# DeepFM on one core: four gathered columns of the last two tiles fetched row by row by SP

## The chip, the cores and the metric

The kernel runs on one NeuronCore of a Trainium2 chip. The metric is the device time of one launch in microseconds (us). TensorE (PE in the profile) multiplies and transposes, VectorE (DVE) and ScalarE (ACT) work on elements, GpSimd (POOL) issues the gathers of table rows, and SyncE (SP) issues all other transfers. Every engine runs its own instructions in their order, and semaphores order the engines among each other.

## The reference

For each of 1024 samples there are 13 numbers `x_num` and 26 row numbers `x_cat`, one in each of 26 tables of 12500 rows. A row holds a vector of 64 values and one weight.

```python
lin  = bias + x_num @ w_num + lin_cat[fid, x_cat].sum(axis=1)
vc   = v_cat[fid, x_cat]                                  # 1024 x 26 x 64, gathered
v    = concatenate([x_num[:, :, None] * v_num, vc], axis=1)
inter = 0.5 * (v.sum(1)**2 - (v*v).sum(1)).sum(axis=1, keepdims=True)
deep = concatenate([x_num, vc.reshape(1024, -1)], axis=1)  # 13 + 26*64 wide
h = relu(deep @ W1 + b1); h = relu(h @ W2 + b2); h = relu(h @ W3 + b3)   # 1024, 512, 256 wide
return lin + inter + h @ Wo + bo
```

All is float32.

## The kernel before

The batch is cut into 8 tiles (0 to 7) of 128 samples, one sample per partition. For each tile, 26 gathers (one per field) bring one table row of 65 floats per sample into `emb[p]`; there are two such buffers and a tile uses `p = t % 2`. Two fields make a pair, 13 pairs in all, and a pair is one block of 128 columns of the deep input. Pairs are worked off in 7 groups: groups 0 to 5 hold two pairs, group 6 holds pair 12 (fields 24 and 25). In the last tile the final three pairs are groups of their own (`LAST_BLOCKS`), in the order 10, 11, 12.

TensorE turns a group (`turn_x`, L283: transposes from `emb` into `xT`, L292), after it has waited for the group's gathers. ScalarE rounds the turned group to `x_hi` (L553) and VectorE keeps the rest as `x_lo` (L694). TensorE then adds three products for each pair and half of the 1024 outputs: `x_hi` by `w1_hi` and `w1_lo` (L310), and `x_lo` by `w1_hi` (L318). So float32 accuracy comes from split operands. `layer1` (L326) asks for the next group's turn between the two halves of the present group. Layers 2 and 3 of tile t-1 are woven into tile t; those of the last tile are a tail of their own after its last group.

GpSimd (L245 to L279) issues `gather(t, p)`: one indirect DMA per field (L260), 208 in all, in the order of tiles and fields. Ahead of tile t (from 2 on), `gather_over` waits until `emb[p]` is free: tile t-2 turned, summed (`sum_done`, from `sum_halves` on VectorE, L720) and squared (`sq_done`, from `squares` on ScalarE, L569). Both stand in tile t-1, behind group 3 of that tile.

SyncE (L202 to L243) loads the weights in 18 chunks of 512 KB through four slots (`load_chunk`, L209: a chunk goes out when the chunk two ahead of it has landed and its slot has been split), then the numeric inputs, one `load_xnum` per tile. Each of these waits on `xnum_ready` until the buffer is free. VectorE splits the numbers of tile t+1 late in tile t (`split_xnum`, L652). After the last of these, SyncE waits for the result and stores it (L242).

What sets the order of the work around the change is thus written out by hand: the order of the code of each engine, and the waits above.

Of the kernel before, what the change touches and what calls it, by code (L numbers as in the profile page):

```python
# [6 lines left out]
F32R = mybir.dt.float32r  # L7
I32 = mybir.dt.int32
ALU = mybir.AluOpType
ACT = mybir.ActivationFunctionType  # L10
# [19 lines left out]

LAST_BLOCKS = BLOCKS[:GROUPS - 2] + [[k] for k in range(2 * (GROUPS - 2), KB)]
LAST_GROUPS = len(LAST_BLOCKS)
# [22 lines left out]
PIECE = 256  # L55
GATHERED = 16


def deepfm(nc, table, x_cat, x_num_rows, x_num, v_num, w_num, W1, W2, W3, vectors, out):
    with ExitStack() as ctx:  # L60
# [20 lines left out]
        wrap = sb("wrap", [P, TILES * FIELDS], I32)  # L81
        first_row = sb("first_row", [P, TILES * FIELDS], I32)
        rows = [sb(f"rows{p}", [P, FIELDS], I32) for p in range(2)]
# [39 lines left out]
        gathered_alone = [sem(f"gathered_alone{n}") for n in range(2)]  # L123
        gather_open = sem("gather_open")
        stored = sem("stored")
        first_row_ready = sem("first_row_ready")
# [47 lines left out]
        def blocks(last):  # L174
            return LAST_BLOCKS if last else BLOCKS

# [25 lines left out]
        @block.sync  # L202
        def _(sp):
            sp.dma_start(cat[:, :], x_cat).then_inc(cat_loaded, 16)

            def load_xnum(t, p):
                sp.dma_start(xnum[p][:, :], x_num[:, bass.ds(t * P, P)]).then_inc(xnum_loaded[p], 16)

            def load_chunk(j):  # L209
                if j >= IN_FLIGHT:  # L210
                    sp.wait_ge(chunk_loaded[chunk_slot(j - IN_FLIGHT)], 16 * ((j - IN_FLIGHT) // RAW_SLOTS + 1))
                if j >= RAW_SLOTS:
                    sp.wait_ge(w_lo_ready, j - RAW_SLOTS + 1)
# [10 lines left out]
                sp.dma_start(dst, src).then_inc(chunk_loaded[chunk_slot(j)], 16)  # L224

            sp.dma_start(wnum_raw, w_num).then_inc(wnum_loaded, 16)
            load_xnum(0, 0)
            for j in range(RAW_SLOTS):
                load_chunk(j)
            load_xnum(1, 1)  # L230
            for j in range(RAW_SLOTS, CHUNKS):
# [12 lines left out]

        @block.gpsimd  # L245
        def _(pool):

            pool.iota(first_row[:, :].rearrange("p (t f) -> p t f", f=FIELDS),
                      pattern=[[0, TILES], [VOCAB, FIELDS]], base=0, channel_multiplier=0).then_inc(first_row_ready, 1)
            pool.memset(ident[:, :], 0.0).then_inc(ident_zero, 1)  # L250
# [3 lines left out]

            def gather(t, p, last=False):
                pool.wait_ge(rows_ready, t + 1)
                pool.sem_inc(gather_open, 1)
                for f in range(FIELDS):
# [9 lines left out]

            def gather_over(t, p, last=False):
# [3 lines left out]
                gather(t, p, last)  # L273

            with pool.Fori(0, (TILES - 4) // 2) as i:
                for p in range(2):
                    gather_over(2 * i + p + 2, p)
            gather_over(TILES - 2, 0)
            gather_over(TILES - 1, 1, last=True)  # L279

        @block.tensor
        def _(pe):
            def turn_x(t, p, g, use, last=False):  # L283

                if last and g in (SPLIT_GROUP, SPLIT_GROUP + 1):
                    pe.wait_ge(gathered_alone[g - SPLIT_GROUP], 2 * GATHERED)
                elif last and g == LAST_GROUPS - 1:
                    pe.wait_ge(gathered[p][GROUPS - 1], 2 * GATHERED * use)
                else:
                    pe.wait_ge(gathered[p][g], 2 * len(BLOCKS[g]) * GATHERED * use)  # L290
# [22 lines left out]
            def lo_products(t, p, g, h, last=False):  # L313

                ends = blocks(last)[g][-1] == KB - 1
                pe.wait_ge(x_lo_ready, group_no(t, g) + 1)
                for n, k in enumerate(blocks(last)[g]):
                    mm = pe.matmul(acc[p][h][:, :], x_lo[slot(p, g)][:, n * P:(n + 1) * P],  # L318
                                   w1_hi[:, k, h * BANK:(h + 1) * BANK], start=False,
                                   stop=k == KB - 1)  # L320
                if ends:
# [3 lines left out]

            def layer1(t, p, g, use, first, last=False):  # L326

# [4 lines left out]
                if not late:  # L332
                    turn_x(t, p, g + 1, use, last)
                hi_products(t, p, g, 1, first, last)
                if late:
                    turn_x(t, p, g + 1, use, last)
                lo_products(t, p, g, 1, last)

            def layer1_end(t, p, use, first, last=False):

# [3 lines left out]
                lo_products(t, p, g - 1, 0, last)  # L344
                turn_x(t, p, g, use, last)
                hi_products(t, p, g - 1, 1, first, last)
# [94 lines left out]

            def tile(t, p, use, first=False, last=False):

# [13 lines left out]
                for g in range(GROUPS - 2):  # L457
                    if not first:
# [6 lines left out]
                        if g == 3:  # L465
# [3 lines left out]
                            layer3(3 * t)  # L469
                    layer1(t, p, g, use, first, last)  # L470
                if last:
                    layer1(t, p, GROUPS - 2, use, first, last)
                layer1_end(t, p, use, first, last)

            pe.wait_ge(ident_ready, 1)
            tile(0, 0, 1, first=True)
            with pe.Fori(0, (TILES - 2) // 2) as i:
                tile(2 * i + 1, 1, i + 1)
                tile(2 * i + 2, 0, i + 2)
            t, p = TILES - 1, (TILES - 1) % 2  # L480
            tile(t, p, TILES // 2, last=True)

# [53 lines left out]
        def _(act):  # L536
# [34 lines left out]

            def tile(t, p, first=False, last=False):
                def split_chunks(n):
# [34 lines left out]
            tile(TILES - 2, 0)  # L608
            t, p = TILES - 1, (TILES - 1) % 2
            tile(t, p, last=True)  # L610

# [18 lines left out]
        def _(dve):  # L630
            def row_numbers(a, b, out, done, n):


                dve.tensor_scalar(wrap[:, a:b], cat[:, a:b], 0.0, float(VOCAB), ALU.is_lt,
                                  ALU.mult).then_inc(rows_step, 1)
# [3 lines left out]
                dve.wait_ge(rows_step, 2 * n + 2)  # L639
                dve.scalar_tensor_tensor(out=out, in0=cat[:, a:b], scalar=0.0, in1=first_row[:, a:b],  # L640
                                         op0=ALU.max, op1=ALU.add).then_inc(done, 1)

            def split_wnum():
# [153 lines left out]
            dve.wait_ge(cat_loaded, 16)  # L797
            dve.wait_ge(first_row_ready, 1)
            row_numbers(0, FIELDS, rows[0][:, :], rows_ready, 0)
# [99 lines left out]
```

## Time and profile before

| | |
|---|---|
| time, median of 3 runs | 285.53 us (285.41 to 285.93) |
| the profiled execution | 285.81 us |
| its span, first to last instruction | 283.6 us |
| TensorE matmuls busy | 242.0 us, 85% of the span |
| GpSimd busy | 200.0 us, 71%, of it 199.0 us in 208 gathers |
| VectorE, ScalarE busy | 123.6 us (44%), 73.3 us (26%) |
| mean granted TensorE clock | 0.982 of full speed |

The sums and instants below are those of the profiled execution. GpSimd's busy share is less than its load: each gather is followed by an idle time of 0.3 us, of which the profile says that the engine waited for nothing. TensorE's 85% is a share of a span that holds a start of some 9 us and a tail without gathers.

### The profile page before, as it was taken

To read this page: it belongs to the slowest core of one execution; us is meant where nothing else is said; L and a number is where in the kernel's file an instruction comes from. 1 tells how busy PE (TensorE), PEld (TensorE's weight loads), DVE (VectorE), ACT (ScalarE), POOL (GpSimd) and SP (SyncE) were. 2 spreads that over 40 slices of the span, in tenths; PEclk is the share of its full clock that TensorE was granted. 3 is DMA by queue.
4 is the path that set the end of the run, shared out by engine and by line. 5 is a ranking of instruction groups with operands and counts; after the bars stand their busy time and mean duration, and the time that the engine had idled before them with its cause. 6 is when DMAs were issued, how large, how long until landed. Compare 5 with 4: busy or idle time off the path is not lost. (4 is left out here: it accounts for less than half of the span.)

```text
span 283.6 us, 3423 instructions
## 1 busy us (share of the span) xinstructions
PE 242.0 (85%) x1168; PEld 190.8 (67%) x1168; DVE 123.6 (44%) x306; ACT 73.3 (26%) x128; POOL 200.0 (71%) x215
## 2 busy tenths in 40 slices
PE   0349888989899879979799879989799979998996
PEld 0237546767788658857687658858588858876785
DVE  1957666538422624125332525126231434325653
ACT  3545554222121213022121313013030402113151
POOL 4777777777777777777777777777777777777400
PEclk9987999999999999999999999999899999999999
DMA  6779888363234333333234332333333332333200
GB/s 214 210 248 254 239 251 233 27 110 29 32 27 28 28 29 34 26 26 28 33 27 27 26 27 34 26 27 27 26 27 27 26 28 26 26 29 27 21 0 3
DMA packets 11881, 18.38 MB, mean 65 GB/s; under 512 B 4096, under 2 KB 5504, under 8 KB 11872
## 3 DMA queue, kind: packets, MB, share of 16 engines
q0 software_dynamic: 6656, 6.94, 29.1%
q1 hardware_dynamic: 5216, 11.33, 12.0%
q8 instruction: 5, 0.08, 0.1%
q14 instruction: 4, 0.03, 0.1%
HBM read 18.25 MB, written 0.00 MB: 64 GB/s over the span
## 5 line engine op out<-in xcount | busy, mean ns | idle before, releaser
L260 POOL DMA_INDIRECT emb<-in_table,rows x208 | 199.0, 957 | 65.7 <-issue 61.6
L310 PE MATMUL acc<-w_hi,x_hi 128*128 128x512 f32 x208 | 88.7, 426 | 0.0
L310 PE MATMUL acc<-w_lo,x_hi 128*128 128x512 f32 x208 | 83.4, 401 | 0.0
L318 PE MATMUL acc<-w_hi,x_lo 128*128 128x512 f32 x208 | 67.2, 403 | 1.7 <-DVE x_lo L694 1.7
L694 DVE TENSOR_TENSOR x_lo<-xT,x_hi 128x256 fp32r<-128x256 f32 (+1 forms) x57 | 22.7, 399 | 93.4 <-ACT x_hi L553 93.4
L553 ACT ACTIVATE x_hi<-xT 128x256 fp32r<-128x256 f32 (+1 forms) x57 | 20.8, 365 | 151.9 <-PE xT L292 151.6
L292 PE MATMUL xT<-ident,emb 128*128 128x128 f32 x104 | 23.0, 296 | 36.6 <-DMA emb<-in_table,rows 36.1
L318 PEld LDWEIGHTS acc<-w_hi,x_lo 128*128 128x128 f32 x208 | 39.5, 192 | 12.4 <-DVE x_lo L694 3.8
L310 PEld LDWEIGHTS acc<-w_hi,x_hi 128*128 128x128 f32 x208 | 40.6, 195 | 8.9 <-ACT x_hi L553 1.6
L292 PEld LDWEIGHTS xT<-ident,emb 128*128 128x128 f32 x104 | 12.6, 145 | 50.2 <-DMA emb<-in_table,rows 36.1
L310 PEld LDWEIGHTS acc<-w_lo,x_hi 128*128 128x128 f32 x208 | 40.5, 195 | 6.2
L682 DVE TENSOR_TENSOR w_lo<-raw,w_hi 128x256 fp32r<-128x256 f32 x72 | 25.7, 420 | 9.2 <-ACT w_hi L539 9.2
L713 DVE TENSOR_REDUCE pair_sum<-emb 128x130 f32<-128x1690 f32 (+1 forms) x8 | 26.1, 3259 | 0.0
L372 PE MATMUL Z<-w_hi,hT_hi 128*128 128x512 f32 x56 | 22.6, 404 | 0.4 <-DVE w_lo L682 0.4
L539 ACT ACTIVATE w_hi<-raw 128x1024 fp32r<-128x1024 f32 x18 | 19.0, 1057 | 15.0 <-DMA raw<-in_W 14.9
L373 PE MATMUL Z<-w_lo,hT_hi 128*128 128x512 f32 x56 | 21.9, 391 | 0.0
L708 DVE SCALAR_TENSOR_TENSOR hT_lo<-hT,hT_hi 128x512 fp32r<-128x512 f32 x14 | 9.7, 692 | 15.2 <-ACT hT_hi L565 15.2
L378 PE MATMUL Z<-w_hi,hT_lo 128*128 128x512 f32 x56 | 16.2, 390 | 0.0
L565 ACT ACTIVATE hT_hi<-hT 128x512 fp32r<-128x512 f32 x14 | 8.4, 599 | 18.2 <-PE hT L386 9.7
L569 ACT ACTIVATE raw<-emb 128x1664 f32<-128x1664 f32 x8 | 12.7, 1588 | 0.0
L372 PEld LDWEIGHTS Z<-w_hi,hT_hi 128*128 128x128 f32 x56 | 10.5, 188 | 2.8 <-issue 0.8
L378 PEld LDWEIGHTS Z<-w_hi,hT_lo 128*128 128x128 f32 x56 | 10.5, 188 | 2.3
(92 smaller groups left out, 176.2 us busy)
## 6 DMA issues: line engine op xcount, KB each, us to landing
raw<-in_W SPq DMA_DIRECT2D x18, 512.0 KB, 4.7
emb<-in_table,rows POOLq DMA_INDIRECT x208, 3.3
emb<-in_w_num SPq DMA_DIRECT2D x1, 504.8 KB, 4.1
raw<-in_v_num SPq DMA_DIRECT2D x1, 416.0 KB, 3.5
xnum<-in_x_num SPq DMA_DIRECT2D x8, 48.0 KB, 2.9
vectors_all<-in_vectors SPq DMA_DIRECT2D x1, 384.0 KB, 6.0
cat<-in_x_cat SPq DMA_DIRECT2D x1, 104.0 KB, 2.0
raw<-in_x_num_rows SPq DMA_DIRECT2D x1, 52.0 KB, 4.7
```

Of the source, the lines that this page charges most:

```text
L260: pool.indirect_dma_start(emb[p][:, f * ROW:(f + 1) * ROW], None, table, bass.IndirectOffsetOnAxis(ap=rows[p][:, f:f + 1], axis=0),).then_ ...
L292: mm = pe.transpose(xT[slot(p, g)][:, n * P:(n + 1) * P], pairs(p, k, k + 1)[:, 0, 1:1 + P], ident[:, :])
L310: pe.matmul(acc[p][h][:, :], x_hi[slot(p, g)][:, n * P:(n + 1) * P], w[:, k, h * BANK:(h + 1) * BANK], start=False, stop=False)
L318: mm = pe.matmul(acc[p][h][:, :], x_lo[slot(p, g)][:, n * P:(n + 1) * P], w1_hi[:, k, h * BANK:(h + 1) * BANK], start=False, stop=k == KB - 1)
L372: pe.matmul(bank[:, 0:H2], hh, w2_hi[:, k, :], start=(k == 0), stop=False)
L373: pe.matmul(bank[:, 0:H2], hh, w2_lo[:, k, :], start=False, stop=False)
L378: mm = pe.matmul(bank[:, 0:H2], hT_lo[half][:, n * P:(n + 1) * P], w2_hi[:, k, :], start=False, stop=(k == H1 // P - 1))
L539: act.activation(chunk_split(j)[0], chunk_raw(j), ACT.Copy).then_inc(w_hi_ready, 1)
L553: act.activation(x_hi[s][:, 0:n], xT[s][:, 0:n], ACT.Copy).then_inc(x_hi_ready, 1)
L682: last = dve.tensor_tensor(lo[:, c:c + PIECE], chunk_raw(j)[:, c:c + PIECE], hi[:, c:c + PIECE].bitcast(F32), ALU.subtract)
L694: dve.tensor_tensor(x_lo[s][:, 0:n], xT[s][:, 0:n], x_hi[s][:, 0:n].bitcast(F32), ALU.subtract).then_inc(x_lo_ready, 1)
L713: dve.tensor_reduce(out[:, :], pairs(p, k0, k1).rearrange("b k e -> b e k"), AX_X, ALU.add).then_inc(pairs_summed, 1)
```

## The change

Fields 24 and 25 (pair 12) of tiles 6 and 7 are no longer gathered by GpSimd. Their 4 x 128 table rows are fetched by SyncE, each by a transfer of its own of 260 bytes, whose byte offset stands in a register of SyncE. The offsets are worked out by VectorE in the first tile (`row_numbers_alone`, five small instructions) and read from SBUF into registers 8 or 16 at a time. The rows land in a buffer `emb_alone`, and ScalarE copies them to their place in `emb[p]` (`bring_home`) behind group 4 of their tile. TensorE waits for that copy ahead of pair 12. In the last tile pair 12 now comes ahead of pairs 10 and 11. The tables of fields 24 and 25 are moved to the front of the table. TensorE's loop over tiles 1 to 6 covers tiles 1 to 4 now, and tiles 5 and 6 are written out.

```diff
-LAST_BLOCKS = BLOCKS[:GROUPS - 2] + [[k] for k in range(2 * (GROUPS - 2), KB)]
+LAST_BLOCKS = BLOCKS[:GROUPS - 2] + [[KB - 1]] + [[k] for k in BLOCKS[GROUPS - 2]]
...
+ALONE = [(t, f) for t in (TILES - 2, TILES - 1) for f in (FIELDS - 2, FIELDS - 1)]
+ROW_BYTES = 4 * ROW
+ALONE_OF = {t: [c for c, (u, _) in enumerate(ALONE) if u == t] for t, _ in ALONE}
+RUN = 32
...
+EARLY_CHUNKS = range(7, CHUNKS, 3)
+EARLY_ROWS = RUN // 4
+BATCH_ROWS = RUN // 2
+EARLY_BATCHES = 2
+BATCHES_BEFORE = {4: 5, 5: 11, 6: 17, 7: 23}
...
+            table_bytes = table.bitcast(U8).rearrange("n e -> (n e)")
+
+            def load_alone(n0, n1):
+
+                c, b = divmod(n0, P)
+                q, i = divmod(b, RUN)
+                found = nc.values_load_multi_w_load_instructions(
+                    rows_alone[q:q + 1, c * RUN + i:c * RUN + i + n1 - n0], engines=[mybir.EngineType.SP], min_val=0,
...
+                for j, at in enumerate(found):
+                    sp.dma_start(emb_alone[b + j:b + j + 1, c * ROW:(c + 1) * ROW].bitcast(U8),
+                                 table_bytes[bass.ds(at, ROW_BYTES)].unsqueeze(0)).then_inc(alone_loaded[c], 16)
...
+            done = 0
             for j in range(RAW_SLOTS, CHUNKS):
                 load_chunk(j)
+                if j in EARLY_CHUNKS:
+                    sp.wait_ge(rows_alone_ready, 1)
+                    load_alone(done, done + EARLY_ROWS)
+                    done += EARLY_ROWS
             sp.dma_start(vectors_all[:, :], vectors.to_broadcast((P, H2 + H3))).then_inc(vectors_loaded, 16)
+            for _ in range(EARLY_BATCHES):
+                load_alone(done, done + BATCH_ROWS)
+                done += BATCH_ROWS
             sp.wait_ge(w_lo_ready, CHUNKS)
...
-            with sp.Fori(0, (TILES - 2) // 2) as i:
-                for p in range(2):
-                    sp.wait_ge(xnum_ready, 2 * i + p + 1)
-                    load_xnum(2 * i + p + 2, p)
+
+            late = done
+            for t in range(2, TILES):
+                while t in BATCHES_BEFORE and done < late + BATCHES_BEFORE[t] * BATCH_ROWS:
+                    load_alone(done, done + BATCH_ROWS)
+                    done += BATCH_ROWS
+                sp.wait_ge(xnum_ready, t - 1)
+                load_xnum(t, t % 2)
+            while done < len(ALONE) * P:
+                load_alone(done, done + BATCH_ROWS)
+                done += BATCH_ROWS
             sp.wait_ge(y_ready, TILES)
...
-            gather_over(TILES - 2, 0)
-            gather_over(TILES - 1, 1, last=True)
+            for t in ALONE_OF:
+                gather_over(t, t % 2, FIELDS - len(ALONE_OF[t]), t == TILES - 1)
...
+                if alone and blocks(last)[g][-1] == KB - 1:
+                    pe.wait_ge(alone_home, list(ALONE_OF).index(t) + 1)
...
+            def bring_home(t, p):
+
+                cs = ALONE_OF[t]
+                for c in cs:
+                    act.wait_ge(alone_loaded[c], P * 16)
+                act.wait_ge(x_turned, group_no(t - 1, 0))
+                act.wait_ge(sum_done, t - 1)
+                act.wait_ge(sq_done, t - 1)
+                act.activation(emb[p][:, ALONE[cs[0]][1] * ROW:], emb_alone[:, cs[0] * ROW:(cs[-1] + 1) * ROW],
+                               ACT.Copy).then_inc(alone_home, 1)
...
-                for g in range(4, len(blocks(last))):
+                x_part(t, p, 4)
+                if alone:
+                    bring_home(t, p)
+                for g in range(5, len(blocks(last))):
                     x_part(t, p, g, last=last)
...
+                if g == 0:
+                    row_numbers_alone()
```

The first place is SyncE among the weight loads (`raw<-in_W`): before, each goes out as its wait ends.

```order
L224 DMA raw<-in_W 128x1024 [waits w_lo_ready,chunk_loaded0]
L224 DMA raw<-in_W 128x1024 [waits w_lo_ready,chunk_loaded1]
L224 DMA raw<-in_W 128x1024 [waits w_lo_ready,chunk_loaded2]
L224 DMA raw<-in_W 128x1024 [waits w_lo_ready,chunk_loaded3]
L224 DMA raw<-in_W 128x1024 [waits w_lo_ready,chunk_loaded0]
```

The same place after the change, where `TENSOR_LOAD` reads offsets into registers and `emb_alone<-in_table 1x260 x8` are eight row transfers.

```order
L244 DMA raw<-in_W 128x1024 [waits w_lo_ready,chunk_loaded0]
L244 DMA raw<-in_W 128x1024 [waits w_lo_ready,chunk_loaded1]
L252 TENSOR_LOAD rows_alone [waits rows_alone_ready]
L257 DMA emb_alone<-in_table 1x260 x8
L244 DMA raw<-in_W 128x1024 [waits w_lo_ready,chunk_loaded2]
L244 DMA raw<-in_W 128x1024 [waits w_lo_ready,chunk_loaded3]
L244 DMA raw<-in_W 128x1024 [waits w_lo_ready,chunk_loaded0]
L252 TENSOR_LOAD rows_alone [waits rows_alone_ready]
L257 DMA emb_alone<-in_table 1x260 x8
```

Eight rows now stand behind every third chunk from chunk 7 on, 32 in all. The other 480 stand behind the last chunk, in 30 batches of 16, with the later `load_xnum` between them.

The second place is the end of SyncE's program: before, the store of the result (`out<-y`) follows on the loop of the `load_xnum` (`xnum<-in_x_num`).

```order
L207 ISA [waits xnum_ready]
L207 DMA xnum<-in_x_num 96x128
L237 REGISTER_ALU
L237 COMPARE_AND_BRANCH
L242 DMA out<-y 128x8 [waits y_ready]
```

After the change, the last `load_xnum` (that of tile 7) and what follows it:

```order
L227 DMA xnum<-in_x_num 96x128 [waits xnum_ready]
L252 TENSOR_LOAD rows_alone
L257 DMA emb_alone<-in_table 1x260 x16
L252 TENSOR_LOAD rows_alone
L257 DMA emb_alone<-in_table 1x260 x16
L252 TENSOR_LOAD rows_alone
L257 DMA emb_alone<-in_table 1x260 x16
L252 TENSOR_LOAD rows_alone
L257 DMA emb_alone<-in_table 1x260 x16
L252 TENSOR_LOAD rows_alone
L257 DMA emb_alone<-in_table 1x260 x16
L292 DMA out<-y 128x8 [waits y_ready]
```

Five batches have come between the last `load_xnum` and the store.

The third place is TensorE in the last tile, at the turn of the first group of one pair (`xT<-ident,emb`): before it waits for gathers.

```order
L318 MATMUL acc10<-w1_hi,x_lo1 128x512
L292 MATMUL xT0<-ident,emb1 128x128 [waits gathered_alone0]
L310 MATMUL acc11<-w1_hi,x_hi1 128x512 [waits x_hi_ready]
L310 MATMUL acc11<-w1_lo,x_hi1 128x512
L310 MATMUL acc11<-w1_hi,x_hi1 128x512
```

After the change:

```order
L372 MATMUL acc10<-w1_hi,x_lo1 128x512
L346 MATMUL xT0<-ident,emb1 128x128 [waits alone_home]
L364 MATMUL acc11<-w1_hi,x_hi1 128x512 [waits x_hi_ready]
L364 MATMUL acc11<-w1_lo,x_hi1 128x512
L364 MATMUL acc11<-w1_hi,x_hi1 128x512
```

This turn waits for ScalarE's copy now, and the two turns after it wait for the gathers of fields 20 to 23, the last that GpSimd issues.

## Rows read from the trace of the kernel before

**Rows 1.** The page: costliest groups, and transfers from issue to landing.

```profile
L260 POOL DMA_INDIRECT emb<-in_table,rows x208 | 199.0, 957 | 65.7 <-issue 61.6
...
raw<-in_W SPq DMA_DIRECT2D x18, 512.0 KB, 4.7
emb<-in_table,rows POOLq DMA_INDIRECT x208, 3.3
...
xnum<-in_x_num SPq DMA_DIRECT2D x8, 48.0 KB, 2.9
```

**Rows 2.** Timeline of GpSimd, start and length in us: gathers 0, 8, 35, 52, 179, 207.

```profile
4.35 1.10 POOL L260 DMA_INDIRECT emb<-in_table,rows  x1 [2.57 <-DVE rows L640]
...
15.01 0.95 POOL L260 DMA_INDIRECT emb<-in_table,rows  x1 [0.30 <-issue]
...
50.05 1.08 POOL L260 DMA_INDIRECT emb<-in_table,rows  x1 [0.30 <-issue]
...
71.62 0.95 POOL L260 DMA_INDIRECT emb<-in_table,rows  x1 [0.30 <-issue]
...
230.47 0.95 POOL L260 DMA_INDIRECT emb<-in_table,rows  x1 [0.30 <-issue]
...
265.51 0.95 POOL L260 DMA_INDIRECT emb<-in_table,rows  x1 [0.30 <-issue]
```

**Rows 3.** Timeline of TensorE around turns (L292) of tiles 6 and 7.

```profile
233.76 0.44 PE L292 MATMUL xT<-ident,emb 128*128 128x128 f32 x2 [1.77 <-DMA emb<-in_table,rows]
...
236.81 0.27 PE L292 MATMUL xT<-ident,emb 128*128 128x128 f32 x1
...
250.71 0.61 PE L318 MATMUL acc<-w_hi,x_lo 128*128 128x512 f32 x2
251.44 0.44 PE L292 MATMUL xT<-ident,emb 128*128 128x128 f32 x2
...
256.39 0.44 PE L292 MATMUL xT<-ident,emb 128*128 128x128 f32 x2 [1.29 <-DMA emb<-in_table,rows]
...
260.67 0.61 PE L318 MATMUL acc<-w_hi,x_lo 128*128 128x512 f32 x2
261.37 0.44 PE L292 MATMUL xT<-ident,emb 128*128 128x128 f32 x2
...
264.40 0.27 PE L292 MATMUL xT<-ident,emb 128*128 128x128 f32 x1
...
267.86 0.39 PE L318 MATMUL acc<-w_hi,x_lo 128*128 128x512 f32 x1
268.86 0.33 PE L292 MATMUL xT<-ident,emb 128*128 128x128 f32 x1 [0.61 <-DMA emb<-in_table,rows]
```

**Rows 4.** SyncE's issues by line (ns min/median/max) and in its timeline.

```profile
L207 SPq DMA_DIRECT2D xnum<-in_x_num x8: 317/330/431, 1.7 to 172.3; - x8
L207 SPq FUSED_REGOPS  x6: 46/46/52, 58.1 to 172.2; - x6
L207 SPq MOVE xnum<-in_x_num x6: 29/29/29, 58.2 to 172.2; - x6
...
L224 SPq DMA_DIRECT2D raw<-in_W x18: 327/328/432, 2.1 to 43.1; - x18
...
33.79 0.38 SPq L224 DMA_DIRECT2D raw<-in_W  x1
...
58.29 0.88 SPq L207 DMA_DIRECT2D xnum<-in_x_num  x2
```

**Rows 5.** Timelines: VectorE, TensorE (tile 1) and ScalarE (tile 7).

```profile
67.34 0.15 DVE L720 TENSOR_TENSOR emb_sum<-pair_sum 128x1 f32<-128x1 f32 x1
...
62.58 0.44 PE L292 MATMUL xT<-ident,emb 128*128 128x128 f32 x2 [0.78 <-DMA emb<-in_table,rows]
...
261.84 0.38 ACT L553 ACTIVATE x_hi<-xT 128x256 fp32r<-128x256 f32 x1 [3.02 <-PE xT L292]
```

More of the change, by code:

```diff
@@ L8 @@
 I32 = mybir.dt.int32
+U8 = mybir.dt.uint8
 ALU = mybir.AluOpType
@@ L56, with deepfm @@
 GATHERED = 16
-def deepfm(nc, table, x_cat, x_num_rows, x_num, v_num, w_num, W1, W2, W3, vectors, out):
+ALONE = [(t, f) for t in (TILES - 2, TILES - 1) for f in (FIELDS - 2, FIELDS - 1)]
+ROW_BYTES = 4 * ROW
+ALONE_OF = {t: [c for c, (u, _) in enumerate(ALONE) if u == t] for t, _ in ALONE}
+RUN = 32
+RUNS = P // RUN
+ALONE_FIELDS = sorted({f for _, f in ALONE})
+GATHERED_FIELDS = FIELDS - len(ALONE_FIELDS)
+EARLY_CHUNKS = range(7, CHUNKS, 3)
[3 more added lines that the diff above has]
+BATCHES_BEFORE = {4: 5, 5: 11, 6: 17, 7: 23}
+def deepfm(nc, table, x_cat, x_cat_alone, x_num_rows, x_num, v_num, w_num, W1, W2, W3, vectors, out):
     with ExitStack() as ctx:
@@ L124, in deepfm @@
         gather_open = sem("gather_open")
+        cat_alone_loaded = sem("cat_alone_loaded")
+        alone_step = sem("alone_step")
+        rows_alone_ready = sem("rows_alone_ready")
+        alone_loaded = [sem(f"alone_loaded{c}") for c in range(len(ALONE))]
+        alone_home = sem("alone_home")
         stored = sem("stored")
@@ L224, in load_chunk @@
                 sp.dma_start(dst, src).then_inc(chunk_loaded[chunk_slot(j)], 16)
+            table_bytes = table.bitcast(U8).rearrange("n e -> (n e)")
[4 more added lines that the diff above has]
+                    rows_alone[q:q + 1, c * RUN + i:c * RUN + i + n1 - n0], engines=[mybir.EngineType.SP], min_val=0,
+                    max_val=(len(ALONE_FIELDS) * VOCAB - 1) * ROW_BYTES,
+                    skip_runtime_bounds_check_because="VectorE clamps the row numbers")[1]
+                for j, at in enumerate(found):
+                    sp.dma_start(emb_alone[b + j:b + j + 1, c * ROW:(c + 1) * ROW].bitcast(U8),
+                                 table_bytes[bass.ds(at, ROW_BYTES)].unsqueeze(0)).then_inc(alone_loaded[c], 16)
             sp.dma_start(wnum_raw, w_num).then_inc(wnum_loaded, 16)
@@ L253, in _, with gather @@
                                pattern=[[-1, P]], channel_multiplier=1).then_inc(ident_ready, 1)
-            def gather(t, p, last=False):
+            def gather(t, p, fields=FIELDS, last=False):
                 pool.wait_ge(rows_ready, t + 1)
                 pool.sem_inc(gather_open, 1)
-                for f in range(FIELDS):
+                for f in range(fields):
                     g, n = divmod(f, 4)
@@ L267, in _, with gather_over @@
             gather(1, 1)
-            def gather_over(t, p, last=False):
+            def gather_over(t, p, fields=FIELDS, last=False):
                 pool.wait_ge(x_turned, group_no(t - 1, 0))
@@ L272, in gather_over @@
                 pool.wait_ge(sq_done, t - 1)
-                gather(t, p, last)
+                gather(t, p, fields, last)
             with pool.Fori(0, (TILES - 4) // 2) as i:
@@ L313, in lo_products @@
             def lo_products(t, p, g, h, last=False):
-                ends = blocks(last)[g][-1] == KB - 1
+                ends = g == len(blocks(last)) - 1
                 pe.wait_ge(x_lo_ready, group_no(t, g) + 1)
@@ L319, in lo_products @@
                                    w1_hi[:, k, h * BANK:(h + 1) * BANK], start=False,
-                                   stop=k == KB - 1)
+                                   stop=ends and k == blocks(last)[g][-1])
                 if ends:
@@ L324, in lo_products, with layer1 @@
                     mm.then_inc(x_used, 1)
-            def layer1(t, p, g, use, first, last=False):
+            def layer1(t, p, g, use, first, last=False, alone=0):
                 late = first and g in LATE_TURNS
@@ L332, in layer1, with layer1_end @@
                 if not late:
-                    turn_x(t, p, g + 1, use, last)
+                    turn_x(t, p, g + 1, use, last, alone)
                 hi_products(t, p, g, 1, first, last)
                 if late:
-                    turn_x(t, p, g + 1, use, last)
+                    turn_x(t, p, g + 1, use, last, alone)
                 lo_products(t, p, g, 1, last)
-            def layer1_end(t, p, use, first, last=False):
+            def layer1_end(t, p, use, first, last=False, alone=0):
                 g = len(blocks(last)) - 1
@@ L344, in layer1_end @@
                 lo_products(t, p, g - 1, 0, last)
-                turn_x(t, p, g, use, last)
+                turn_x(t, p, g, use, last, alone)
                 hi_products(t, p, g - 1, 1, first, last)
@@ L440, in tail_l3_lo, with tile @@
                 return mm
-            def tile(t, p, use, first=False, last=False):
+            def tile(t, p, use, first=False, last=False, alone=0):
                 if first:
@@ L469, in tile @@
                             layer3(3 * t)
-                    layer1(t, p, g, use, first, last)
+                    layer1(t, p, g, use, first, last, alone)
                 if last:
-                    layer1(t, p, GROUPS - 2, use, first, last)
-                layer1_end(t, p, use, first, last)
+                    layer1(t, p, GROUPS - 2, use, first, last, alone)
+                layer1_end(t, p, use, first, last, alone)
             pe.wait_ge(ident_ready, 1)
             tile(0, 0, 1, first=True)
-            with pe.Fori(0, (TILES - 2) // 2) as i:
+            with pe.Fori(0, (TILES - 4) // 2) as i:
                 tile(2 * i + 1, 1, i + 1)
                 tile(2 * i + 2, 0, i + 2)
+            tile(TILES - 3, 1, TILES // 2 - 1)
+            tile(TILES - 2, 0, TILES // 2, alone=len(ALONE_OF[TILES - 2]))
             t, p = TILES - 1, (TILES - 1) % 2
-            tile(t, p, TILES // 2, last=True)
+            tile(t, p, TILES // 2, last=True, alone=len(ALONE_OF[t]))
             half_k, quarter = H1 // P // 2, H2 // 2
@@ L570, in squares, with tile @@
                                ACT.Square, accum_out=emb_sq[:, :]).then_inc(sq_done, 1)
-            def tile(t, p, first=False, last=False):
+            def bring_home(t, p):
[7 more added lines that the diff above has]
+                               ACT.Copy).then_inc(alone_home, 1)
+            def tile(t, p, first=False, last=False, alone=False):
                 def split_chunks(n):
@@ L607, in _ @@
                     tile(2 * i + 2 + p, p)
-            tile(TILES - 2, 0)
+            tile(TILES - 2, 0, alone=True)
             t, p = TILES - 1, (TILES - 1) % 2
-            tile(t, p, last=True)
+            tile(t, p, last=True, alone=True)
             def tail_hi(turned, bank, hi, done):
```

51 lines of the change are left out of this document (39 added, 12 removed).

## The prediction

> **What bounds the kernel now.** I read the page's costliest groups first, then GpSimd's timeline, then TensorE's timeline of the last two tiles, and last SyncE's issues, because the change turns that idle queue into a busy one.
>
> GpSimd never stops. Each gather takes 0.95 us and the next starts 0.30 us later [rows 1, 2]. From gather 52 (the first of tile 2, at 71.62) to gather 207 (the last, at 265.51) there are 155 steps in 193.89 us, 1.251 us each, with no longer gap at a tile's edge. A gather lands 3.3 us after its issue [rows 1]. So at first sight the 208 gathers are the path, and four fewer are worth 5.0 us.
>
> TensorE shows that this is too much. In tiles 6 and 7 it hardly waits either [rows 3]. The reader should know how a wait looks there. A matmul of 512 columns is shown 0.39 us long, but the next starts 0.23 us after it (two of them together take 0.61). So the idle time in brackets is some 0.16 short of the true wait, and a wait under 0.16 has no bracket. The group 5 of tile 6 (fields 20 to 23) is turned at 233.76 after a wait; gather 179, its last, went out at 230.47, and 3.3 later is 233.77 [rows 2, 3]. Pair 12 of tile 6, at 236.81, waits for nothing. From there to the end these turns of tile 7 wait for gathers:
>
> - group 2 at 251.44: the matmul before it started at 250.94, so 0.50 - 0.23 = 0.27;
> - group 3 at 256.39: 1.29 + 0.17 = 1.46;
> - group 4 at 261.37: 0.47 - 0.23 = 0.24;
> - pair 12 at 268.86: 1.00 - 0.23 = 0.77.
>
> The sum is 2.74 us. All else from 233.76 on is TensorE's own work or the tail behind it. Earlier gathers can give back 2.74 and no more.
>
> **The change part by part.** *GpSimd.* Tile 6 has two gathers fewer, so each gather of tile 7 is 2 x 1.251 = 2.50 us earlier; pair 12 of tile 7 needs none. Are the four waits all gone? TensorE would turn group 3 at 256.39 - 0.27 - 1.46 = 254.66 and its gathers land at 256.39 - 2.50 = 253.9. Group 4: wanted at 259.40, landed at 258.9. The last gather (field 23) goes out at 260.5 and lands at 263.8, wanted at 268.86 - 2.74 = 266.1. All in time, group 4 by 0.5. Up to gather 179 nothing moves, so 233.76 stays. Gain: 2.74.
>
> *TensorE* does the same matmuls. *ScalarE* copies 130 columns twice; the 256-column copy takes 0.38 us [rows 5], so less than that, in a queue idle for 3.02 us ahead of its next work. *VectorE* has five small instructions more in tile 0, some 1 us, where the weights are late anyway. I take these at nothing.
>
> *SyncE's pace* decides. It must issue 512 row transfers, and the last two columns must be home when the last tile turns pair 12. Before, that turn stood at 264.40 (pair 10); 1.97 earlier it is 262.4. Less a copy of 0.4 the rows must have landed by 262.0, so with the 2.9 us that a load of numbers takes [rows 1] the last must be out by 259.1.
>
> Price of one row. The nearest row is a load of numbers with its offset in a register: 317 to 342 ns, with a MOVE of 29 ns ahead of it that belongs to it [rows 4]. Two such loads, with one MOVE and one FUSED_REGOPS (46) between them, take 0.88, so the three gaps are (0.88 - 2 x 0.342 - 0.029 - 0.046) / 3 = 0.04 each. But that load has 96 pieces, a row has one. A weight chunk of 128 pieces takes 0.328, one of 2 x 128 pieces 0.38 [rows 4]: about 0.04 us per hundred pieces. So I put a row at 0.28, and with a MOVE and two gaps at 0.39. Below nothing it cannot go; with no credit for fewer pieces it is 0.43.
>
> By the Trainium skill (Perfetto Trace Analysis, section "DMA Instruction — HWDGE (DVE, Sync)") the profiled window of such an issue holds the making of all its descriptors and, at its end, the increments that the transfer's engines do not make. The first would shorten a row's issue, the second lengthen it, and no row here has a transfer of one piece; by the page alone the sum stays between the two values above.
>
> Reading the registers is not in this trace. At least it is one register instruction, 46 ns for a batch; at most 59 ns for each of 16 registers (a register instruction and a gap rounded up), 0.94 us. I take the middle, 0.5 us, or 0.03 per row, as one instruction fills all 16. So c = 0.42 per row.
>
> Start. Chunk 17 went out at 43.1 [rows 4]. Each block of eight rows holds SyncE for 0.5 + 8 x 0.39 = 3.6 us. Loads land 4.7 after their issue with two in flight [rows 1], so about 1 us of a block shows: I put chunk 17 at 47.1 and TensorE's tile 0 later by 2. Then come the last chunk and the vectors, two loads, two numeric loads, four more: 10 loads at 0.45, 4.5 us. The end of the issues is 47.1 + 4.5 + 480c = 51.6 + 480c: at c = 0.42 it is 253.2, in time by 5.9. It is late from c = 0.432 on, and the gain is used up at c = 0.438. Ten ns per row are 4.8 us: this is the whole risk. The numbers of tile 7 stand behind 400 of the rows, at about 219, and are wanted near 233.
>
> *The late weights.* GpSimd must not find tile 0's buffer taken at gather 52. Its sum is done at 67.49, 4.1 us ahead of 71.62 [rows 2, 5], and TensorE waits 0.78 for a gather on the way there. So a delay up to 4.9 costs nothing; I expect 2. Without that cover each us later costs one.
>
> *Contention.* Under the weight loads gathers 8 to 35 came every 1.298 us instead of 1.251 [rows 2]. Rows move 260 bytes per 0.42 us against 512 KB per 2.3 us, so I take zero; the bound is below.
>
> **The rivals.** *First: a row costs what the nearest row does.* Then c = 0.43 + 0.03 = 0.456 with the gaps unrounded, the issues end at 270.5, pair 12 is late by 11.4, and the time is 285.53 - 2.74 + 11.4 = 294.2. It decides from c = 0.438 on. For it speaks that back-to-back issues take up to 431 ns [rows 4]; against it that rows have one piece.
>
> *Second: registers are read one by one.* At 0.059 us each, c = 0.39 + 0.059 = 0.449: end at 267.1, late by 8.0, 290.8. For it: 16 registers need 16 writes. Against it: FUSED_REGOPS does several register operations in 46 ns. The Trainium skill (Runtime: NRT & Kernel Launch, section "Instruction fetch mechanics") puts such a load at about 200 ns per register even in bulk; by it c would be 0.59, the end 334.8 and the time some 358. The trace before has no such load to weigh it with.
>
> *Third: gathers slow down* beside the rows as they did beside the weights, 0.047 us each. Gathers 52 to 179 are 127 steps, 6.0 us, which move 233.76: 288.8. The byte counts speak against it.
>
> *Fourth: GpSimd's four gathers are worth 5.0 us:* 280.5. TensorE's missing idle time speaks against it.
>
> **How the numbers follow.** The median before (285.53) is 0.28 below the profiled execution (285.81); I take the 2.74 off the median: 282.8. Its own range is 282.2 to 284.9, up to rows that are late by two. Two tenths of a per cent, 0.6 us, is about what a measurement of this kernel tells from no change. Chances: forecast 0.58 (0.56 faster, 0.02 same); first rival 0.17 (0.01 faster, 0.01 same, 0.15 slower); second 0.14 (0.01 same, 0.13 slower); third 0.06 (0.02 each); fourth 0.03 faster; anything else 0.02 (0.01 same, 0.01 slower). That is 0.62 faster, 0.07 same, 0.31 slower. The range 282.0 to 293.0 leaves out the fourth, most of the first and a part of the second, some 0.18.
>
> **What would show it.** On SyncE: start to start of the row issues, 0.39, and the register load of a batch, 0.5; the last row out near 253, ahead of 259. On TensorE: 233.76 as before, no idle time ahead of the turns of tile 7, pair 12 among them. On GpSimd: the last gather out near 260.5, steps of 1.251. On ScalarE: the copy not idle ahead of it for `emb_alone`. The prediction is wrong if that copy waits, if TensorE's turn at 233.76 moves, or if GpSimd stops at gather 52.

## The result and the profile after

The change is faster by about half of what was forecast: 284.19 us (median of 20 runs, 283.1 to 286.79) against 285.54 us (20 runs, 285.14 to 286.57) on the same chip, a ratio of 0.9953 with a 95% interval of 0.994 to 0.9966. That is 1.35 us, where 2.74 were forecast. 284.19 lies in the forecast's own range of 282.2 to 284.9, but not for its reason: the upper part of that range stood for rows that come too late, and none did. The 20 times after spread over 3.7 us, those before over 1.4. The profiled execution took 284.06 us, span 282.0.

The page after, with the groups that answer to [rows 1]:

```profile
L312 POOL DMA_INDIRECT emb<-in_table,rows x204 | 196.1, 961 | 64.6 <-issue 61.3
...
raw<-in_W SPq DMA_DIRECT2D x18, 512.0 KB, 4.8
...
emb<-in_table,rows POOLq DMA_INDIRECT x204, 3.3
```

Four gathers are gone and a gather lands as fast as before. The timeline of GpSimd after, at gathers 0, 9, 52, 179 and 203, the last ([rows 2]):

```profile
4.42 1.12 POOL L312 DMA_INDIRECT emb<-in_table,rows  x1 [2.74 <-DVE rows L713]
...
16.33 1.80 POOL L312 DMA_INDIRECT emb<-in_table,rows  x1 [0.30 <-issue]
...
72.81 0.94 POOL L312 DMA_INDIRECT emb<-in_table,rows  x1 [0.30 <-issue]
...
231.44 0.94 POOL L312 DMA_INDIRECT emb<-in_table,rows  x1 [0.30 <-issue]
...
261.48 0.94 POOL L312 DMA_INDIRECT emb<-in_table,rows  x1 [0.30 <-issue]
```

Gather 52 is 1.19 us later than before, gather 179 still 0.97 later. From gather 52 on the step is 1.249 us, so all of this is lost in the time of the weight loads, 0.72 of it in gather 9 alone, which takes 1.80 instead of 1.08. The same gather before:

```profile
16.26 1.08 POOL L260 DMA_INDIRECT emb<-in_table,rows  x1 [0.31 <-issue]
```

TensorE's turns of tiles 6 and 7 after ([rows 3]):

```profile
234.76 0.44 PE L346 MATMUL xT<-ident,emb 128*128 128x128 f32 x2 [1.71 <-DMA emb<-in_table,rows]
237.85 0.27 PE L346 MATMUL xT<-ident,emb 128*128 128x128 f32 x1
...
252.50 0.38 PE L346 MATMUL xT<-ident,emb 128*128 128x128 f32 x2
255.95 0.38 PE L346 MATMUL xT<-ident,emb 128*128 128x128 f32 x2
260.63 0.38 PE L346 MATMUL xT<-ident,emb 128*128 128x128 f32 x2
263.64 0.27 PE L346 MATMUL xT<-ident,emb 128*128 128x128 f32 x1
265.86 0.27 PE L346 MATMUL xT<-ident,emb 128*128 128x128 f32 x1
267.37 0.27 PE L346 MATMUL xT<-ident,emb 128*128 128x128 f32 x1
```

The turn that stood at 233.76 stands at 234.76. Behind it no turn waits any more, pair 12 at 263.64 neither. So this execution's span adds up: the four waits give 2.74 back, the late turn takes 1.00, matmuls that follow each other a little more slowly take 0.21, the tail gives 0.07: 1.60, as the spans say (283.6 and 282.0).

SyncE's issues by line (ns min/median/max, then first and last start) and a stretch of its timeline ([rows 4]), and the copy on ScalarE:

```profile
L252 SPq TENSOR_LOAD <-rows_alone x34: 710/1228/1323, 19.7 to 242.9; - x34
L257 SPq MOVE emb_alone<-in_table x512: 29/29/29, 20.4 to 249.4; - x171
L257 SPq DMA_DIRECT2D emb_alone<-in_table x512: 227/228/353, 20.5 to 249.5; - x171
...
45.30 2.57 SPq L257 DMA_DIRECT2D emb_alone<-in_table  x8
47.96 0.41 SPq L244 DMA_DIRECT2D raw<-in_W  x1
```

```profile
261.05 0.39 ACT L609 ACTIVATE x_hi<-xT 128x256 fp32r<-128x256 f32 x1 [2.72 <-PE xT L346]
261.33 0.31 ACT L636 ACTIVATE emb<-emb_alone 128x130 f32<-128x130 f32 x1
```

Eight rows take 2.57, seven steps of 0.33 and one issue of 0.23; a batch of 16 numbers takes 1.23. The last row goes out at 249.5, and the copy at 261.33 has nothing to wait for. So the pace, which was the whole risk, held with room to spare; the loss is elsewhere. Nor does this execution pay for the rows at gather 52: that gather follows on its neighbour without a longer gap.

### The profile page after: what moved, and what is told of

Read it like the earlier page. It is cut to its first block and busy times, and to the rows that moved or that the text cites. A ratio compares the mean times of both kernels' runs of the same rounds, so it can differ in the third digit from the quotient of the medians.

```text
span 282.0 us, 4448 instructions
## 1 busy us (share of the span) xinstructions
PE 244.5 (87%) x1168; PEld 193.5 (69%) x1168; DVE 124.1 (44%) x311; ACT 73.3 (26%) x130; POOL 197.0 (70%) x212
## 5 line engine op out<-in xcount | busy, mean ns | idle before, releaser
L312 POOL DMA_INDIRECT emb<-in_table,rows x204 | 196.1, 961 | 64.6 <-issue 61.3
L364 PE MATMUL acc<-w_hi,x_hi 128*128 128x512 f32 x208 | 90.0, 433 | 2.1 <-ACT x_hi L609 2.1
L364 PE MATMUL acc<-w_lo,x_hi 128*128 128x512 f32 x208 | 84.7, 407 | 0.0
L372 PE MATMUL acc<-w_hi,x_lo 128*128 128x512 f32 x208 | 68.8, 410 | 2.0 <-DVE x_lo L785 2.0
L372 PEld LDWEIGHTS acc<-w_hi,x_lo 128*128 128x128 f32 x208 | 40.3, 196 | 12.6 <-DVE x_lo L785 3.3
L364 PEld LDWEIGHTS acc<-w_lo,x_hi 128*128 128x128 f32 x208 | 41.2, 198 | 6.9
L346 PEld LDWEIGHTS xT<-ident,emb 128*128 128x128 f32 x104 | 13.3, 146 | 41.6 <-DMA emb<-in_table,rows 24.8
L427 PE MATMUL Z<-w_lo,hT_hi 128*128 128x512 f32 x56 | 22.2, 396 | 0.0
```

Source lines behind the costliest of these rows:

```text
L312: pool.indirect_dma_start(emb[p][:, f * ROW:(f + 1) * ROW], None, table, bass.IndirectOffsetOnAxis(ap=rows[p][:, f:f + 1], axis=0),).then_ ...
L346: mm = pe.transpose(xT[slot(p, g)][:, n * P:(n + 1) * P], pairs(p, k, k + 1)[:, 0, 1:1 + P], ident[:, :])
L364: pe.matmul(acc[p][h][:, :], x_hi[slot(p, g)][:, n * P:(n + 1) * P], w[:, k, h * BANK:(h + 1) * BANK], start=False, stop=False)
L427: pe.matmul(bank[:, 0:H2], hh, w2_lo[:, k, :], start=False, stop=False)
```

## The experiments

Ratios are to the kernel before on the same chip, with their 95% intervals; "spread" is the longest less the shortest time of a kernel.

### First: gain and cost apart, and two guesses at the cost

`e4_no_fetch` keeps the four gathers away and fetches nothing in their place.

```diff
-EARLY_CHUNKS = range(7, CHUNKS, 3)
+EARLY_CHUNKS = range(0)
...
-                if g == 0:
-                    row_numbers_alone()
...
-                if alone:
-                    bring_home(t, p)
```

> Leaves out fields 24 and 25 of tiles 6 and 7 altogether: no rows, no row numbers, no copy; pair 12 of these tiles is computed from what older tiles left in the buffer. Order of the last tile and buffers as in the change. This is the gain alone. If the prediction's sum of four waits is right: 285.5 - 2.7 = 282.8, gather 179 at 230.5, the turn of group 5 of tile 6 at 233.8, no wait behind it. If GpSimd's time is the path: 280.5. Theory C: matmul pitch 228 ns; theory D: 234 ns and 283.0.

Measured: 0.9927 (0.9909 to 0.9944). Its turn of group 5 of tile 6:

```profile
233.51 0.44 PE L340 MATMUL xT<-ident,emb 128*128 128x128 f32 x2 [1.76 <-DMA emb<-in_table,rows]
```

No turn behind it waits. So the gain alone is 0.0073 of 286.34, 2.1 us (1.6 to 2.6): less than the 2.74 of the sum, and far from 5.0.

`e3_rows_unused` fetches all rows as the change does, and gathers all fields as before; the copy is left out, and the last tile has its old order.

```diff
-                gather_over(t, t % 2, FIELDS - len(ALONE_OF[t]), t == TILES - 1)
+                gather_over(t, t % 2, FIELDS, t == TILES - 1)
...
-            tile(TILES - 2, 0, alone=True)
+            tile(TILES - 2, 0)
...
```

> All 512 rows are fetched as in the change, but nobody uses them: GpSimd gathers all 26 fields in every tile, the order of the last tile and TensorE's waits are those of before. This is the cost alone. Theory A and theory B: 1.0 us over before, 286.5. No cost (as the prediction had it): 285.5. Theory C (row transfers slow TensorE): matmuls of 512 columns follow each other at 234 ns, as after the change, instead of 228; theory D (it is not the transfers but where the buffers lie): 234 here too.

Measured: 1.0037 (1.0012 to 1.0062), spread 3.5 us. The fetch costs about 1.1 us, and gain and cost together are near the change's 0.9953. In its profiled execution one step of GpSimd stands out, from gather 51 to 52:

```profile
70.35 0.94 POOL L314 DMA_INDIRECT emb<-in_table,rows  x1 [0.31 <-issue]
75.40 0.94 POOL L314 DMA_INDIRECT emb<-in_table,rows  x1 [4.11 <-PE xT L346]
```

That is the wait for tile 0's buffer, which the prediction held to be covered.

`e1_no_early` takes the 32 rows from between the weight chunks and puts them behind the last one; `e2_late_numbers` also moves the five small VectorE instructions.

```diff
-EARLY_CHUNKS = range(7, CHUNKS, 3)
+EARLY_CHUNKS = range(0)
...
-EARLY_BATCHES = 2
+EARLY_BATCHES = 4
```

and in the second also

```diff
-                if g == 0:
+                if g == 3:
                     row_numbers_alone()
```

> The 32 rows between the weight chunks go out behind the chunks instead; the five small VectorE instructions stay in tile 0. Theory A (the 1.0 us by which gather 179 is late comes from VectorE and GpSimd meeting in tile 0: the small instructions close the gap ahead of four w_lo instructions, and gather 9 takes 1.80 us instead of 1.08): gather 9 again takes about 1.8 us, gather 179 goes out at 231.2 to 231.4, the turn of group 5 of tile 6 stands at 234.5 to 234.8, time 284.0. Theory B (the rows between the chunks hold up the weights and so the gathers): gather 179 at 230.5, that turn at 233.8, time 283.2. Both: the last row goes out near 258, and ScalarE's copy for tile 7 still does not wait.

> As the run without early rows, but the five small VectorE instructions stand behind group 3 of tile 0 instead of group 0. Theory A: gather 9 takes 0.95 to 1.1 us, gather 179 goes out near 230.5 unless another gather is met in the same way, time 283.2. Theory B: no difference from the run without early rows, 283.2 in both. If both show 284.0, neither theory holds.

Measured: 0.9997 (0.9981 to 1.0014) and 0.9965 (0.994 to 0.9989). The two differ only in the place of the small instructions, and their intervals just overlap. Neither was a clean test: the rows moved stand ahead of the numeric loads now, and SyncE's queue is in order. The numbers of tile 2 went out at 74.75 in the first, instead of 62.76 after the change, and GpSimd waited at gather 78, a tile later:

```profile
74.75 1.48 SPq L227 DMA_DIRECT2D xnum<-in_x_num  x1
...
107.67 0.94 POOL L313 DMA_INDIRECT emb<-in_table,rows  x1 [1.38 <-PE xT L347]
```

### Second: the same without that fault

`f1_rows_last` reads 32 numbers to a batch and puts one batch between the last chunk and the numeric loads, so that these go out at 59 to 60 again; the small instructions stand behind group 3. `f2_numbers_first` has them behind group 0, as the change.

```diff
-EARLY_CHUNKS = range(7, CHUNKS, 3)
-BATCH_ROWS = RUN // 2
-EARLY_BATCHES = 2
-BATCHES_BEFORE = {4: 5, 5: 11, 6: 17, 7: 23}
+EARLY_CHUNKS = range(0)
+BATCH_ROWS = RUN
+EARLY_BATCHES = 1
+BATCHES_BEFORE = {4: 3, 5: 6, 6: 9, 7: 12}
...
```

> No row stands between the weight chunks; 32 rows stand behind the last chunk and the other 480 behind the numeric loads, read 32 to a batch; the small VectorE instructions stand behind group 3 of tile 0. Cause 1 (small VectorE instructions meeting a gather) and cause 2 (rows that hold up the weights until GpSimd finds its buffer taken at gather 52) are both taken away: no gather over 1.25 us long, no step over 1.6 us at gathers 51 and 77, gather 179 within 0.4 of 230.5, the last row out near 257, ratio to before about 0.9925, as without any rows (0.9927). If row transfers cost something by themselves, it stays above 0.995.

> As the run with rows last, but the small VectorE instructions stand behind group 0 of tile 0, as in the change. Cause 1 alone: one gather of tile 0 takes 1.5 to 1.8 us, the gathers up to 179 are 0.6 to 1.0 us later than with rows last, ratio about 0.995. If cause 2 is all, this run equals the run with rows last.

Measured: 0.9921 (0.9903 to 0.9938) and 0.9925 (0.9907 to 0.9942), spreads of 1.0 us. Both stand at the gain without any rows. The theory that the small instructions cost 1.0 us falls: where they stand makes no measurable difference, and a gather of 1.8 us is met with them elsewhere too, only later (first the run with rows last, then the other):

```profile
34.59 1.81 POOL L313 DMA_INDIRECT emb<-in_table,rows  x1 [0.30 <-issue]
```

```profile
16.39 1.80 POOL L313 DMA_INDIRECT emb<-in_table,rows  x1 [0.30 <-issue]
```

`f3_old_places` and `f4_before` ask for TensorE's slower step.

```diff
-        first_row = sb("first_row", [P, FIELDS], I32)
-        rows_alone = sb("rows_alone", [RUNS, len(ALONE) * RUN], I32)
-        emb_alone = sb("emb_alone", [P, len(ALONE) * ROW])
+        numbers = sb("numbers", [P, TILES * FIELDS], I32)
+        first_row = numbers[:, 0:FIELDS]
+        rows_alone = numbers[0:RUNS, FIELDS:FIELDS + len(ALONE) * RUN]
...
         y = sb("y", [P, TILES])
+        emb_alone = sb("emb_alone", [P, len(ALONE) * ROW])
```

> As the run with rows last, but every buffer that the kernel before has lies at its old address (the new ones lie in spare room and at the end). Theory D (the addresses make TensorE's 512-column matmuls follow each other at 234 instead of 228 ns): 228 here and some 0.3 us faster. If it is the chip or something else: the pitch and the time of the run with rows last.

> The kernel before once more, for a second profile of it on the chip of these runs. If the matmul pitch of 228 ns belongs to the kernel it is 228 here; if it belongs to the chip, 234. Gather 52 near 71.6, gather 179 near 230.5, four waits of 2.7 us in sum in tile 7.

Measured: 1.224 (1.2215 to 1.2266), and a single execution of 285.08 us. The first is no test of the time, since reading the numbers from their new place took three times as long; the register loads of f3_old_places, then of f1_rows_last (32 numbers each, ns min/median/max):

```profile
L253 SPq TENSOR_LOAD <-numbers x16: 6662/6725/6742, 46.6 to 310.6; - x16
```

```profile
L252 SPq TENSOR_LOAD <-rows_alone x16: 2057/2119/2127, 45.6 to 240.7; - x16
```

SyncE's last row went out at 327 us instead of 253, and GpSimd stood still for 18.6 us ahead of tile 7. But TensorE's matmuls answer the question. The same group of 32 matmuls between 60 and 200 us (busy, mean ns of one) in f3_old_places, f4_before and f1_rows_last:

```profile
L429 PE MATMUL Z<-w_lo,hT_hi 128*128 128x512 f32 x32 | 12.5, 391 | 0.0
```

```profile
L373 PE MATMUL Z<-w_lo,hT_hi 128*128 128x512 f32 x32 | 12.5, 390 | 0.0
```

```profile
L428 PE MATMUL Z<-w_lo,hT_hi 128*128 128x512 f32 x32 | 12.7, 396 | 0.0
```

With the old addresses a matmul is as short as before the change, with rows in flight; it is 6 ns longer where the buffers were shifted, and in e4_no_fetch without any rows as well. So it is the addresses and not the transfers.

### Third: the early rows alone, the addresses, and a better version

`g1_early_back` is f2_numbers_first with one line of the change back; `g4_after` is the change itself.

```diff
-EARLY_CHUNKS = range(0)
+EARLY_CHUNKS = range(7, CHUNKS, 3)
```

> The run with rows last and numbers behind group 0, plus one thing: 32 rows stand between the weight chunks again, 8 behind each of chunks 7, 10, 13 and 16, as in the change. If these rows are the cost (they hold up the weights, and in some executions GpSimd finds tile 0's buffer taken at gather 52): ratio 0.995 to 0.997, times spread over 3 us, chunk 17 at 48 to 51. If they are not: 0.992 to 0.9925 and a spread of 1 us.

> The change once more, on the chip of these runs and with a second profile: ratio 0.995 as before, times spread over 3 us. If the early rows are the cost, slow executions of it show a step over 2 us at gather 52, fast ones none.

Measured: 0.9979 (0.9947 to 1.001), spread 4.2 us, and 0.9942 (0.9923 to 0.9962), spread 3.9 us. The early rows are the cost. Both profiled executions are long ones (287.46 and 287.35 us) and show how. First GpSimd and VectorE of g4_after, at gathers 51 and 52 and at the end of tile 0's sum:

```profile
71.22 0.95 POOL L312 DMA_INDIRECT emb<-in_table,rows  x1 [0.30 <-issue]
74.08 0.94 POOL L312 DMA_INDIRECT emb<-in_table,rows  x1 [1.91 <-PE xT L346]
...
72.96 0.15 DVE L811 TENSOR_TENSOR emb_sum<-pair_sum 128x1 f32<-128x1 f32 x1
```

The sum ends at 73.11 and the gather starts 0.97 later, a distance that is the same to 0.01 in e1_no_early, e3_rows_unused and g1_early_back, whose steps to gather 52 are long as well (the row names TensorE, which had long been done). In the profiled execution of the result the sum ended at 69.59, and gather 52 found the buffer free. Now SyncE and TensorE of g1_early_back; the second fence has in each row the length, the busy time and count of TensorE, its weight loads, VectorE, ScalarE and GpSimd, then the granted clock:

```profile
48.40 2.57 SPq L257 DMA_DIRECT2D emb_alone<-in_table  x8
51.07 0.41 SPq L244 DMA_DIRECT2D raw<-in_W  x1
```

```profile
47.00:58.00 11.00, 8.22 (x28) 6.51 (x29) 4.69 (x14) 4.38 (x8) 8.25 (x10) 0.69 0.74 185
```

The same stretch of f2_numbers_first:

```profile
47.00:58.00 11.00, 10.61 (x52) 8.31 (x51) 6.81 (x17) 4.70 (x7) 8.43 (x9) 1.00 0.56 93
```

Chunk 17 goes out at 51.07, against 43.9 without early rows. TensorE gets through 28 matmuls in 11 us where it did 52: it is idle more, and its granted clock is 0.69 on the mean there, so for part of the stretch it ran at 1.2 instead of 2.4 GHz. Tile 0's sum ends at 75.11, 6.7 us later than in f2_numbers_first, where 3.15 us of cover were left; gather 52 goes out 3.5 later (76.08 and 72.54).

The clock goes with these long steps. In all four profiled executions where gather 52 waits (e1_no_early, e3_rows_unused, g1_early_back, g4_after) its mean is 0.69 in 36 to 47 or in 47 to 58 us; in all others it is 0.84 or more in both stretches, in the profiled execution of the result too. And e1_no_early has no row between its chunks, chunk 17 at 46.42, and its sum still ends at 73.02. Its row for the same stretch:

```profile
47.00:58.00 11.00, 9.54 (x34) 7.53 (x34) 5.95 (x18) 3.96 (x6) 8.26 (x10) 0.69 0.73 143
```

So a late chunk 17 is not the whole of the delay. What the clock adds by itself was not tried.

`g2_aligned` is f1_rows_last with 32 spare bytes; `g3_three_one` is that with the columns divided otherwise, the last tile's pairs in the old order, and waits to match:

```diff
+        spare32 = sb("spare32", [P, 8])
         rows = [sb(f"rows{p}", [P, FIELDS], I32) for p in range(2)]
```

```diff
-ALONE = [(t, f) for t in (TILES - 2, TILES - 1) for f in (FIELDS - 2, FIELDS - 1)]
+ALONE = [(TILES - 2, f) for f in range(FIELDS - 3, FIELDS)] + [(TILES - 1, FIELDS - 1)]
...
```

> The run with rows last, plus 32 spare bytes ahead of the row numbers' buffers, so that the operands of TensorE lie as before the change, at multiples of 64 bytes, instead of 32 off. If that is what made the matmul pitch 234 ns: 228, and 0.3 to 0.9 us less than with rows last (some 150 matmuls of tiles 6 and 7 at 6 ns less), ratio 0.989 to 0.991. If not: 234 and 0.992.

> The aligned run, but the four columns are fields 23, 24 and 25 of tile 6 and field 25 of tile 7. GpSimd has one gather less ahead of the turn of group 5 of tile 6, where TensorE waits for 1.7 us also after the change: that wait shrinks by 1.25, everything behind it is 1.25 earlier, ratio 0.985 to 0.987. If the rows come too late for tile 6 (384 of them must be home by 230), ScalarE's copy waits and it is slower than the aligned run.

Measured: 0.9933 (0.9915 to 0.9952), matmuls of 395 ns in the group above: the multiple of 64 bytes brings back a part, and no time that can be measured. The three-and-one split gives 0.9872 (0.9854 to 0.9889), median 282.17 against 285.80: the fastest of all kernels here, and outside the interval of the change. Its turn of group 5 of tile 6 waits for 0.69 instead of 1.7:

```profile
232.92 0.41 PE L352 MATMUL xT<-ident,emb 128*128 128x128 f32 x2 [0.69 <-DMA emb<-in_table,rows]
```

### Fourth: how the early rows act

`h1_held_up` is f2_numbers_first with SyncE held up at the same four places.

```diff
+                if j in (7, 10, 13, 16):
+                    sp.wait_ge(rows_alone_ready, 1)
+                    for _ in range(50):
+                        sp.sem_inc(held, 1)
...
```

`h2_two_each` is f2_numbers_first with the early rows spread out.

```diff
-EARLY_CHUNKS = range(0)
-EARLY_ROWS = RUN // 4
+EARLY_CHUNKS = range(6, CHUNKS)
+EARLY_ROWS = 2
...
```

`h3_old_order` is f1_rows_last with the old order of the last tile.

```diff
-LAST_BLOCKS = BLOCKS[:GROUPS - 2] + [[KB - 1]] + [[k] for k in BLOCKS[GROUPS - 2]]
+LAST_BLOCKS = BLOCKS[:GROUPS - 2] + [[k] for k in range(2 * (GROUPS - 2), KB)]
...
```

> The run with rows last and numbers behind group 0, plus 50 semaphore increments by SyncE behind each of chunks 7, 10, 13 and 16: they move no byte and hold SyncE for about as long as a block of eight rows (2.5 to 3.5 us). If the rows between the chunks cost because SyncE, busy with them, issues the next weight chunk late: ratio 0.995 to 0.998 and a spread of 3 us, as with the rows back. If they cost by their transfers: 0.9925 and a spread of 1 us.

> The same 32 rows go out early, but two behind each chunk from chunk 6 on (24), and eight behind the last chunk, in place of blocks of eight. If a block of 3.3 us lets the two chunks in flight run dry, holds of about 1 us do not, since chunks go out every 2.3 us: chunk 17 at 43 to 45, ratio 0.992 to 0.993. If any row between chunks costs: above 0.995.

> The run with rows last, but the last tile uses its pairs in the old order 10, 11, 12. The last gathers (fields 20 to 23) land near 262.5 and 265.0, pair 10 is wanted near 263.5 and pair 11 near 266: no new wait, ratio 0.992 as with rows last, so the new order is worth nothing. If pair 10 or 11 waits for a gather: up to 1 us more, ratio 0.9955.

Measured: 0.9952 (0.9927 to 0.9977) with a spread of 3.3 us, 0.9932 (0.9908 to 0.9956) with 2.3, and 0.9915 (0.9896 to 0.9935) with 1.1. SyncE held up without a byte moved costs as the change does, though the interval touches that of f2_numbers_first; its spread does not. The ten chunks from chunk 8 on took 25.4 us to issue in h1_held_up, and 22.2 in f2_numbers_first:

```profile
22.71 25.44 SPq L245 DMA_DIRECT2D raw<-in_W  x10
```

```profile
22.10 22.16 SPq L244 DMA_DIRECT2D raw<-in_W  x10
```

Two rows behind each chunk give a ratio that can't be told from no early rows; their spread, and chunk 17 at 45.9, lie between the two. The new order of the last tile is worth nothing: without it the ratio is the same.

## Why the prediction was wrong

**The step that failed** is the one on the late weights: "a delay up to 4.9 costs nothing; I expect 2", which put the rows between the chunks at nothing. In the profiled execution it came out as said: chunk 17 went out at 47.96 (47.1 was forecast) and tile 0's sum ended 2.1 later than before. But the number was worked out from one execution, and the delay has a spread. In the five profiled executions with SyncE held up between chunks, chunk 17 goes out between 47.8 and 51.5, and the sum ends between 69.5 and 75.1: in two of them 2.0 and 2.1 later than before, in three of them 5.6 to 7.6, over the 4.9 that were to cost nothing. What lies under the cover brings nothing back, what lies over it is paid in full, so the mean cost is not the cost of the mean delay. The cover was also too large by 1.0: the sum has to end 0.97 ahead of the gather, so 71.62 - 67.49 - 0.97 = 3.16 us were free before the change ([rows 2, 5]), and 0.78 on TensorE. f2_numbers_first and g1_early_back, 0.9925 and 0.9979, put the early rows at 1.5 us; against the change itself (0.9953 and 0.9942), which also reads 16 numbers to a batch, it is 0.5 to 0.8, with intervals that touch. That the price is paid at gather 52 is seen in three long executions with early rows; where an execution near the median pays it is not shown.

**The gain** was to be 2.74 and "no more", and this term was too large. The four waits went, as the trace shows (in f4_before, the second profile of before, they add up to 2.68), and GpSimd's four gathers were not worth 5.0. But the five kernels without early rows and with two columns in each tile (e4, f1, f2, g2, h3) stand at 0.9915 to 0.9933, which is 1.9 to 2.4 us. Of the rest, 0.2 is TensorE's longer matmuls behind the turn of group 5, which the prediction took as unchanged. The other 0.1 to 0.6 is not settled: gather 179 goes out at 230.2 to 231.7 in these five and at 229.7 and 230.5 in the two profiles of before, and it is lost beside the weight splits of VectorE, where gathers take 0.95 to 1.8 us.

**SyncE's pace** came out near the sum, from terms that were both off: 0.32 from row to row instead of 0.39 (the issue of one piece takes 0.228, not 0.28), and 1.23 for 16 numbers instead of 0.5, over the upper bound of 0.94. So the second rival had half of its mechanism right. Loads of 8, 16 and 32 numbers took 0.71, 1.23 and 2.12 us, 0.06 for each number beyond eight; but two numbers (in h2_two_each) took 0.65, hardly less than eight:

```profile
L252 SPq TENSOR_LOAD <-rows_alone x12: 650/656/681, 17.3 to 46.3; - x12
```

It did not decide, because the row itself cost 0.07 less than the sum had put it at. 0.322 + 1.23 / 16 is 0.40 per row, and the last row went out at 249.5, where 253.2 was said. The Trainium skill (Runtime: NRT & Kernel Launch, section "Instruction fetch mechanics") has some 200 ns per register even in bulk, and speaks of registers loaded from HBM. Here the numbers lie in SBUF, and the measurement decides: it gives 77 ns for each of 16 from the buffer of the change and 210 ns for each of 32 from the one of f3_old_places.

**Contention** was rightly taken as nothing: from gather 52 on the step is 1.249 us beside the rows, and was 1.251 before. **VectorE's** five small instructions and **ScalarE's** two copies cost nothing that shows; the copy waits for no row. **The turn at 233.76** was named as what would prove the prediction wrong, and it moved by 1.00. Alone it tells little: it stands at 235.03 and 234.46 in f1 and f2, which have no early rows, and at 233.06 in f4_before. GpSimd stopping at gather 52 was named too, and in g4_after, the change itself, it did.

## What to carry to other kernels

A queue that looks idle is not free while it also issues what another engine waits for: extra issues belong where nobody is behind them, or, as far as six runs tell, spread thin, and each load that they are put ahead of must be looked at. When a delay lies under a cover, ask how much it varies before it is called hidden, and read the cover up to the instruction that really restarts. And fetch by another way where the wait stands earliest: three columns for tile 6 and one for tile 7 gave 1.3%, two and two gave 0.5 to 0.8.

## What was not expected of the hardware

Reading numbers into registers depends on where they lie: 32 took 2.12 us from a buffer at a multiple of 64 bytes and 6.72 us from one 40 bytes off, a part of a wider buffer; which of the two differences does it was not tried. Matmuls of 512 columns were 6 ns longer (396 against 390 ns) after every buffer behind `first_row` had moved by 864 bytes, and 395 long with 896; that it is their operands' addresses is shown by f3_old_places, which address matters is open. Among VectorE's weight splits a gather can take 1.80 us instead of 0.95: gather 9 in four profiles, gather 23 in another, and 2.88 for gather 10 in g1_early_back; that the splits do it, and why only now and then, was not tried.
